# P V formed as z transposed, with the softmax scale moved ahead of it, and the lists' one-hots built on another engine

**Profiler page.** How to read it: one execution, slowest core, us unless ns; L and a number is a source line. 1 busy time by engine, 2 the same in 40 slices (tenths; PEclk the granted TensorE clock), 3 DMA queues, 4 the chain that set the end, 5 groups by cost and what they waited for, 6 DMA issues and landing times.

```text
span 873.2 us, 23268 instructions
## 1 busy us (share of the span) xinstructions
PE 755.9 (87%) x7469; PEld 655.6 (75%) x7470; DVE 501.4 (57%) x1394; ACT 474.5 (54%) x1184; POOL 387.0 (44%) x380
## 2 busy tenths in 40 slices
PE   4789989998898987425898898899999999999995
PEld 3678878787787876314787777777888888888884
DVE  4767797888888778761544554555333333333332
ACT  4678777777777768112555555555444444444441
POOL 3002136363645445202565556655454444444432
PEclk9999999999999999656999999999999999999998
DMA  8202120202030201021343334232222222232222
GB/s 309 84 2 80 44 99 19 96 19 96 18 108 9 81 1 38 1 72 37 86 96 90 84 90 95 58 70 42 48 48 48 48 48 47 43 48 42 47 36 26
DMA packets 32994, 53.55 MB, mean 61 GB/s; under 512 B 4352, under 2 KB 27520, under 8 KB 30784
## 3 DMA queue, kind: packets, MB, share of 16 engines
q0 software_dynamic: 14976, 20.46, 14.0%
q1 hardware_dynamic: 16976, 25.32, 8.5%
q10 hardware_dynamic: 1008, 7.34, 2.5%
HBM read 38.69 MB, written 14.42 MB: 61 GB/s over the span
## 4 chain that ended last, share of the span: by engine, by line
PE 68%; DVE 18%; issue 7%; ACT 4%; DMA 1%; DVEq 1%; POOL 0%; SPq 0%; POOLq 0%; ACTq 0%
PE bank L468 20%; PE bank L469 20%; PE bank L470 19%; PE bank L514 3%; PE bank L508 2%; DVE rows L1055 2%; PE bank L484 2%; DVE probs L1022 1%; DVE pt L1005 1%; PE bank L500 1%; DVE bn L1043 1%; ACT pt L831 1%; DVE zt_lo L1005 1%; DVE lead L1098 1%; DVE y_rows L1385 1%
## 5 line engine op out<-in xcount | busy, mean ns | idle before, releaser
L1371 DVE TENSOR_TENSOR pt<-probs 128x512 f16<-128x512 f32 x156 | 139.6, 899 | 263.5 <-ACT probs L963 263.5
L1531 POOL DMA_INDIRECT out<-y_rows,tile_id x78 | 125.7, 1612 | 198.7 <-DVE y_rows L1385 180.6
L962 ACT ACTIVATE probs<-bank 128x512 f16<-128x512 f32 x156 | 93.1, 597 | 214.0 <-PE bank L470 204.6
L468 PE MATMUL bank<-e_w,probs 128*128 x624 | 170.7, 274 | 15.6 <-DVE y_rows L1385 15.6
L468 PE MATMUL bank<-v_hi,e_w 128*128 128x256 f16 x624 | 172.4, 276 | 7.6 <-issue 4.3
L469 PE MATMUL bank<-v_lo,e_w 128*128 128x256 f16 x624 | 172.3, 276 | 0.0
L470 PE MATMUL bank<-v_hi,e_w 128*128 128x256 f16 x624 | 172.3, 276 | 0.0
L469 PE MATMUL bank<-e_w,probs 128*128 x624 | 170.7, 274 | 0.0
L470 PE MATMUL bank<-e_w,pt 128*128 x624 | 170.6, 273 | 0.0
L1520 POOL DMA_INDIRECT rows<-normed,tile_id x78 | 79.9, 1025 | 56.0 <-issue 46.2
L822 ACT ACTIVATE probs<-probs,low 128x128 f32<-128x128 f32 x256 | 99.3, 392 | 6.9 <-DVE low L1022 6.7
(11 more groups left out here) (194 smaller groups left out, 1735.7 us busy)
## 6 DMA issues: line engine op xcount, KB each, us to landing
stage<-in_expert_w SPq DMA_DIRECT2D x9, 1024.0 KB, 4.9
stage<-in_expert_w ACTq DMA_DIRECT2D x7, 1024.0 KB, 5.1
e_w<-in_attn_w SPq DMA_DIRECT2D x3, 768.0 KB, 7.3
x_in<-in_x SPq DMA_DIRECT2D x8, 256.0 KB, 4.6
ctxt<-in_ctx_t SPq DMA_DIRECT2D x8, 256.0 KB, 2.6
x_res<-in_x SPq DMA_DIRECT2D x8, 256.0 KB, 3.0
out<-x SPq DMA_DIRECT2D x8, 256.0 KB, 2.2
normed<-rows SPq DMA_DIRECT2D x8, 256.0 KB, 2.2
```

The source lines that it names most:

```text
L468: pe.matmul(dst, left_hi, right_hi, start=first, stop=False, skip_group_check=check)
L962: act.activation(act_hi[:, q, :, :], flat, ACT.Gelu_apprx_tanh, scale=1.0 / W_SCALE).then_inc(gelu_hi_done, 1)
L1371: dve.tensor_tensor(act_lo[:, q, :, :], act_f[:, q % 2, :, :], act_hi[:, q, :, :], ALU.subtract).then_inc(act_ready, 1)
L1531: pool.indirect_dma_start(out=out_flat, out_offset=bass.IndirectOffsetOnAxis(ap=tile_id[:, t, sub:sub + 1], axis=0), in_=y_out[:, sub, :], ...
```

**Starting point.**

| | before |
|---|---|
| time, median of 3 (lowest to highest) | 874.42 us (873.95 to 874.67) |
| profiled execution: its time, its span | 875.06 us, 873.2 us |
| busy share of PE, DVE, ACT, POOL | 87%, 57%, 54%, 44% |

**Reference program.**

```python
def reference(x, ctx, mask, WQ, bQ, WK, bK, WV, bV, WO, bO, router_w, up_w, down_w):
    # x, ctx (16, 128, 256); 16 heads of 64; all float32
    q, k, v = heads(layernorm(x) @ WQ.T + bQ), heads(ctx @ WK.T + bK), heads(ctx @ WV.T + bV)
    s = einsum('bhqd,bhkd->bhqk', q, k) / 8
    alpha = softmax(where(mask == 0, -32767, s))
    z = einsum('bhqk,bhkd->bhqd', alpha, v)
    x = x + merge(z) @ WO.T + bO
    # mixture of 8 experts, 4 chosen for each token
    n = layernorm(x)
    w = softmax(n @ router_w); top, index = top_k(w, 4); top = top / sum(top)
    y = gelu(n @ up_w[e]) @ down_w[e]          # for the experts in index
    return x + sum(top * y)
```

**Patch.** The product P V is formed with V as the stationary operand, so that the bank receives z transposed, two heads in the two halves of its partitions. z's own transposes on TensorE, the tile `z` and VectorE's multiplication by the reciprocal of the row sums are gone. GpSimd multiplies the probabilities by that reciprocal before they are transposed, once for each b; VectorE takes the reciprocals in two halves. VectorE builds the one-hots `in_row` of the lists, and GpSimd keeps the block one-hots and `spread`; both move from slot 1 to slot 2.

```diff
-SPLIT_USES = ("z", "p0", "p1", "xn", "x2")
+SPLIT_USES = ("p0", "p1", "xn", "x2")
...
+        def find_rows(dve, pair):
+            dve.wait_ge(routing, ROUTE_STEPS * pair + ROUTE_SLOTS)
+            dve.tensor_copy(slot_float[:, :, :], slot_parts[:, :, :, :].rearrange("p k b e -> p k (b e)")).then_inc(row_ready, 1)
+            dve.wait_ge(row_ready, pair + 1)
+            apart(dve)
+            for n in range(2 * EXPERTS):
+                found = dve.tensor_scalar(in_row[:, n, :], row_number[:, :], slot_row[:, n:n + 1], None, ALU.is_equal)
+            found.then_inc(in_row_ready, 1)
+
+        def find_blocks(engine, pair):
...
             def p_transpose(i, g, b):
                 dst = open_t(i, g, f"p{b}")
-                pe.wait_ge(exp_done, 8 * (HG * i + g - 1) + 4 * b + 4)
+                pe.wait_ge(p_scaled, 2 * (HG * i + g - 1) + b + 1)
...
             def wo(i, g):
                 gg = (g - 2) % HG
-                pe.wait_ge(t_lo_done, t_use(i, g, "z") + 1)
+                pe.wait_ge(zt_lo_done, HG * i + g - 1)
...
-                        last = three(z_bank[:, (GH * b + j) * DK:(GH * b + j + 1) * DK], pt_hi[:, b, j, :],
-                                     pt_lo[:, b, j, :], v_hi[:, b, v], v_lo[:, b, v], True, True)
+                        dims = slice(DK * (j % 2), DK * (j % 2) + DK)
+                        tok = slice((2 * b + j // 2) * SEQ, (2 * b + j // 2 + 1) * SEQ)
+                        last = three(z_bank[dims, tok], v_hi[:, b, v], v_lo[:, b, v], pt_hi[:, b, j, :],
+                                     pt_lo[:, b, j, :], True, True)
...
-                if real(i, g - 2):
-                    z_transpose(i, g)
...
-                    t_high(i, g, "z", zt_hi[:, :, :, :])
+                    act.wait_ge(pv_done, 2 * (HG * i + g - 2) + 2)
+                    act.activation(zt_hi[:, :, :, :].rearrange("p b j t -> p (b j t)"), z_bank[:, :],
+                                   ACT.Copy).then_inc(zt_hi_done, 1)
...
+            def inverse(i, g, b):
+                n = HG * i + g
+                dve.wait_ge(exp_done, 8 * n + GH * (b + 1))
+                if not isinstance(i, int) or n >= 1:
+                    dve.wait_ge(p_scaled, 2 * (n - 1) + b + 1)
+                    apart(dve)
+                heads = slice(GH * b, GH * (b + 1))
+                dve.reciprocal(inv[:, heads], total[:, g % 2, heads]).then_inc(inv_done, 1)
...
@@ VectorE's slot @@
                 if real(i, g - 2):
-                    t_low(i, g, "z", zt_hi[:, :, :, :], zt_lo[:, :, :, :])
+                    dve.wait_ge(zt_hi_done, HG * i + g - 1)
+                    dve.tensor_tensor(zt_lo[:, :, :, :].rearrange("p b j t -> p (b j t)"), z_bank[:, :],
+                                      zt_hi[:, :, :, :].rearrange("p b j t -> p (b j t)"), ALU.subtract).then_inc(zt_lo_done, 1)
...
+                if real(i, g - 1):
+                    inverse(*((i, g - 1) if g else (i - 1, HG - 1)), 1)
...
                     probs_low(0)
                     probs_low(1)
+                if real(i, g):
+                    inverse(i, g, 0)
...
+                if g == 2 and real_pair(i, -2) and real_pair(i, 0):
+                    if not isinstance(i, int) or i >= 3:
+                        dve.wait_ge(t_full, t_use(i - 1, 3, "list1") + 1)
+                    find_rows(dve, i - 2)
...
-                    dve.reciprocal(inv[:, :], total[:, (g - 1) % 2, :]).then_inc(inv_done, 1)
...
-                    dve.tensor_tensor(z[:, :, :, :].rearrange("p b h d -> p (b h) d"),
-                                      z_bank[:, :].rearrange("p (h d) -> p h d", d=DK),
-                                      bcast(inv[:, :].rearrange("p (h n) -> p h n", n=1), [P, 2 * GH, DK]),
-                                      ALU.mult).then_inc(z_done, 1)
...
+            def scale_probs(i, g, b):
+                pool.wait_ge(inv_done, 2 * (HG * i + g) + b + 1)
+                apart(pool)
+                part = probs[:, g % 2, b, :, :]
+                pool.tensor_tensor(part, part, bcast(inv[:, GH * b:GH * (b + 1)].unsqueeze(2), [P, GH, SEQ]),
+                                   ALU.mult).then_inc(p_scaled, 1)
...
@@ GpSimd's slot @@
+                if real(i, g - 1):
+                    scale_probs(*((i, g - 1) if g else (i - 1, HG - 1)), 1)
...
-                if g == 1 and real_pair(i, -2) and real_pair(i, 0):
+                if g == 2 and real_pair(i, -2) and real_pair(i, 0):
...
-                    find_rows(pool, i - 2)
+                    find_blocks(pool, i - 2)
+                if real(i, g):
+                    scale_probs(i, g, 0)
```

More of the change, by code:

```diff
@@ L83, in bank_uses @@
     uses = []
-    if real(i, group - 2):
-        uses.append("z")
     if real(i, group - 1):
@@ L178, in xattn_ffn @@
         pt_hi, pt_lo = pt[:, 0, :, :, :], pt[:, 1, :, :, :]
-        z = sb("z", [P, 2, GH, DK], F32)
         zt_hi = sb("zt_hi", [P, 2, 2, SEQ], F16)
@@ L305, in xattn_ffn @@
         pv_done = sem("pv_done")
-        z_done = sem("z_done")
+        p_scaled = sem("p_scaled")
+        zt_hi_done, zt_lo_done = sem("zt_hi_done"), sem("zt_lo_done")
         wo_done = sem("wo_done")
@@ L325, in xattn_ffn @@
         table_mm = sem("table_mm")
+        placed = sem("placed")
         gather_done = sem("gather_done")
@@ L356, in apart @@
             engine.nop(nofuse=True)
[L358 to L362, removed]
+        def find_rows(dve, pair):
[7 more added lines that the diff above has]
+        def find_blocks(engine, pair):
+            blocks, full = [P, 2 * EXPERTS, BLOCKS], [P, 2 * EXPERTS, 3, BLOCKS]
             engine.wait_ge(row_ready, pair + 1)
             apart(engine)
-            blocks = [P, 2 * EXPERTS, BLOCKS]
             engine.tensor_tensor(block_gap[:, :, :], bcast(slot_start[:, :].unsqueeze(2), blocks),
                                  bcast(block_start[:, :].unsqueeze(1), blocks), ALU.subtract).then_inc(gap_ready, 1)
-            for n in range(2 * EXPERTS):
-                found = engine.tensor_scalar(in_row[:, n, :], row_number[:, :], slot_row[:, n:n + 1], None, ALU.is_equal)
-            found.then_inc(in_row_ready, 1)
             engine.wait_ge(gap_ready, pair + 1)
@@ L375, in find_rows @@
             apart(engine)
-            full = [P, 2 * EXPERTS, 3, BLOCKS]
             engine.tensor_tensor(spread[:, :, :, :], bcast(in_block[:, :, :].unsqueeze(2), full),
@@ L537, in pv @@
                 if not isinstance(i, int) or real(i, g - 2):
-                    pe.wait_ge(z_done, HG * i + g - 1)
+                    pe.wait_ge(zt_lo_done, HG * i + g - 1)
                 pe.wait_ge(v_ready, HG * i + g)
@@ L1210, in slot @@
                     route(i, g, 2)
-                if real(i, g - 1):
-                    s = HG * i + g - 1
-                    dve.wait_ge(exp_done, 8 * s + 8)
-                    dve.reciprocal(inv[:, :], total[:, (g - 1) % 2, :]).then_inc(inv_done, 1)
                 if routes:
@@ L1218, in slot @@
                     route(i, g, 11)
-                if real(i, g - 1):
-                    dve.wait_ge(pv_done, 2 * s + 2)
-                    dve.wait_ge(inv_done, s + 1)
-                    dve.tensor_tensor(z[:, :, :, :].rearrange("p b h d -> p (b h) d"),
-                                      z_bank[:, :].rearrange("p (h d) -> p h d", d=DK),
-                                      bcast(inv[:, :].rearrange("p (h n) -> p h n", n=1), [P, 2 * GH, DK]),
-                                      ALU.mult).then_inc(z_done, 1)
                 if finishes:
@@ L1321, in _ @@
             find_rows(dve, PAIRS - 2)
+            find_blocks(dve, PAIRS - 2)
             for g in range(1, HG):
@@ L1332, in _ @@
             find_rows(dve, PAIRS - 1)
+            find_blocks(dve, PAIRS - 1)
             dve.wait_ge(routing, ROUTE_STEPS * PAIRS)
@@ L1354, in _ @@
                                                    op0=ALU.is_equal, op1=ALU.mult))
-            dve.tensor_tensor(at, spare, earlier, ALU.add).then_inc(inv_done, 1)
-            dve.wait_ge(inv_done, STEPS + 1)
+            dve.tensor_tensor(at, spare, earlier, ALU.add).then_inc(placed, 1)
+            dve.wait_ge(placed, 1)
             table_step(7, dve.tensor_scalar(one_hot_f[:, :], tile_row[:, :], at, None, ALU.is_equal))
```

**Predicted.** No engine fills the 41.9 us trip; fixed orders and waits between TensorE and VectorE set it. About 2.5 us of gains against 3 us of new waits made each of eight trips 0.3 to 0.5 us longer: 877.5 us, 863 to 889.

**Effect.** The edit cost 7.0% of the run time.

The changed kernel takes 936.54 us (935.18 to 938.52, 4 runs) beside 874.54 us for the kernel before (873.95 to 877.47, 4 runs): ratio 1.0704, 95% interval 1.0671 to 1.0736. It is 62 us slower. Three lines of the page of the changed kernel follow: its span, the busy time of each engine and the granted clock of TensorE in tenths, in 40 slices.

The account below looks back on a forecast made before the run.

Parts of the forecast that it names:

- 3 us a trip of waits behind GpSimd: Attention loop: TensorE waits for GpSimd's scaling between exponentials and transposes, about 2 us in slot 0, 1 us in slot 3.
- 2.5 us of gains: Attention loop: about 2.5 us of z's waits go with its way of multiplication, transpose, high and low part.
- 3 to 4 us of one-hots: VectorE, per trip: gains sixteen one-hots, 0.25 us each in the tail, estimated with overlap at 3 to 4 us.
- the multiplications of z that went away: VectorE, per trip: loses four multiplications at 0.69 us, 2.8 us, and pays four more reciprocals, 0.8 us.
- VectorE 1 to 2 us busier: VectorE, per trip: net busy 1 to 2 us more, 37 to 37.5 of 41.9 us.
- some 6 us of idle time: VectorE's idle time in a 41.9 us trip, of which it is busy 35.5 us.
- wait 2 us in slot 0: TensorE waits about 2 us: scaling of b = 0 comes after the context's low part, which waits for ScalarE.
- 1 us in slot 3: TensorE waits about 1 us for the scaling, which stands behind GpSimd's block one-hots.
- GpSimd is no busier: GpSimd, per trip: gives back 9.6 us of one-hots and takes eight scalings, 9.4 us.
- The products with V cost the same: TensorE: moving 128 columns instead of 64 in each product with V costs as much or a little more.

**Why the prediction was wrong.**

Forecast were 877.5 us, 863 to 889, from costs and gains that nearly cancel; measured were 936.5 us, 7.0% over the kernel before. The forecast was slower too, but by 3 us in the whole kernel: 3 us a trip of waits behind GpSimd, less 2.5 us of gains. The larger cause was not in that sum, so it is in part luck that the direction came out.

**The main cause.** VectorE builds the sixteen one-hots of the expert lists ahead of the normalisation of x2, whose transposes are next in TensorE's own order. With this part of the change alone, z left as it was, the kernel took 909.1 us, 35 of the 62 us. In the changed kernel the one-hots held VectorE for 5.5 us, TensorE stood idle for 5.7 us each trip, and then ran at 1.2 instead of 2.4 GHz for the projection and the scores. Moving the one-hots one place down, behind that normalisation, brought 28 us back (908.6 us) although they still lasted 5.5 us.

**The step that failed: the one-hots were counted as busy time.** I set 3 to 4 us of one-hots against the multiplications of z that went away, found VectorE 1 to 2 us busier against some 6 us of idle time, and priced nothing more. Idle time spread over a trip doesn't take in a block of work at one place. I looked for TensorE's new waits behind GpSimd only and never asked what stands behind the one-hots in VectorE's queue. That place could be seen: the changed kernel puts them in front of the normalisation, and in the kernel before TensorE waited 0.17 us for that normalisation, so it had no slack there.

**The size of that term was off too.** A one-hot was priced from the tail of the kernel, where GpSimd is idle and sixteen fill 2.7 us. In the loop GpSimd works beside them and they took 5.5 us. With GpSimd's block part held back until they were done they took 2.69 us and the kernel 915.3 us, 21 us less. VectorE became 4.3 us busier in a trip, not 1 to 2; with the block part held back it was 1.9 us, so the term fits where GpSimd is idle. (On 35.5 us, 1 to 2 us more are 36.5 to 37.5 us; the forecast's 37 to 37.5 us was a slip and changed nothing.)

**The scaling on GpSimd: right in kind, the second place wrong, the sum too small.** I expected TensorE to wait 2 us in slot 0, where GpSimd does the low part of the context ahead of the scaling, and 1 us in slot 3, behind the block one-hots. TensorE did wait twice in a trip, 4.0 us together: once behind the context's low part (2.2 us), and once at the start of slot 2 (1.8 us), behind the reciprocal root for x2, which waits for VectorE's statistics (6.4 us in one trip) and holds up a scaling whose input is ready. With the scaling ahead of those the waits were gone and the kernel took 913.1 us, 23 us less. The second half of the change is so the lesser cause. It costs before any one-hot is built: two slots of the second pair took 12.04 and 13.89 us instead of 8.66 and 9.35 us, at a granted clock of 0.86 and 0.88. The block one-hots as an obstacle came to light only when they were held back and the one-hots on VectorE stood behind the normalisation: TensorE then waited 4.3 us for the scaling in slot 3 and the kernel took 921.8 us.

**The clock was left out.** In the sum each new wait of TensorE had its own length. Behind the 5.7 us wait the granted clock was 0.56 for 5.2 us, and in slot 2 alone twelve matmuls cost 1.2 us more.

**The gain had no row behind it.** The sum set 2.5 us a trip of z's waits against the new ones. In the kernel before, z's transposes waited 11.0 us in six trips, 1.8 us a trip, and 10.3 of the 11.0 us were for the bank of the lists. With the scaling first and the one-hots behind the normalisation, the three slots of a trip without one-hots took 32.5 us in the mean of four trips and 32.6 us in the kernel before: no gain is seen.

**What held.** The multiplications of z, 0.69 us each, are gone; GpSimd is no busier (20.1 us a trip, 21.3 before). The products with V cost the same, as forecast: one slot's 24 matmuls, now of 128 columns each, filled 0.86 us, and those of 64 columns before them 0.86 us.

**What stays open.** The kernel with both orders changed takes 892.8 us, 18 us above the one before. In its loop the excess is in the slot with the one-hots, 3.0 us a trip, where VectorE is busy 11.6 of 12.3 us; this part was read from the trace and not isolated by a run. Another 2.9 us are lost before its first one-hot, and no run explains them. Nor was z's new way run with the one-hots back on GpSimd.

**What to carry to other kernels.**

Before work moves to an engine with idle time, look at what follows it in that engine's queue, and which other queue has that result next: here 5.5 us of work ahead of a 0.7 us normalisation stopped TensorE for 5.7 us in each trip. A new step put into a dependency chain goes ahead of the instructions of its engine that wait for something late, or it takes over their waits. Price an instruction of VectorE from a stretch in which GpSimd is as busy as it will be beside it.

**What the runs showed of the hardware.**

- VectorE's one-hots (tensor_scalar, 128x128, float16 from and to SBUF) took 2.69 us for sixteen with GpSimd idle, 4.66 us with GpSimd's three block instructions beside them and 5.50 us with a scaling beside them too; single ones lasted up to 1.63 us. It was GpSimd's tensor_tensor operations that held them up: two or three were counted in the 0.62 us of `block_gap` and the 1.58 us of `spread`, seven in the 0.94 us of the tensor_scalar between them, edges included, in each of four kernels. That the work of an engine off the critical path doubles that of another was not in my sum.
- TensorE's half clock followed not only a wait of 5.7 us. In the second pair of the changed kernel the granted clock fell during a wait of 2.9 us, and the matmuls of 256 columns behind it lasted 0.42 us until it rose again; behind a later wait of 2.1 us they first lasted 0.27 us and went to 0.42 us about 1.3 us after that wait had ended.
- Two products with V of 64 stationary columns each, side by side in the two halves of the array, passed 128 moving columns each in the time of two of 128 stationary and 64 moving columns: 24 filled 0.86 us either way.
